# Selective scan: du times B computed token-major and turned into PSUM

## The edit

The dBu of 30 of the 32 states is made another way. TensorE turns du (delta times u) of a sequence once, so that tokens lie on the partitions (`du_turn`). For each state, ScalarE or GpSimd multiplies it by B as one scalar per partition (`scaled`), and TensorE turns the result back into one of three PSUM banks (`dBu`), which the scan reads. Only the pair 0 of sequence 0 is still made by a product on VectorE with spread B rows. The decay factors now lie in SBUF in a ring of four. No B rows are loaded from HBM, C rows have eight slots, and the loads of the second layer's weights wait for the memory that this takes. All orders are new: two of three size sums go to VectorE, the third sum and rounding come behind the last decay factors on ScalarE, all C products are GpSimd's, and the low parts of the second layer's weights go from GpSimd to VectorE.

```diff
-BANK_B = 4
-BANKS_DA = (5, 6, 7)
-SLOTS_B, SLOTS_C = 2, 4
+BANKS_G = (5, 6, 7)
+SLOTS_C = 8
+RING_DA, RING_G = 4, 4
+DIRECT = [(j, *n) for j, _, kind, *n in ORDERS["dve"] if kind == "dbu"]
+TURNED = [(j, n) for j in range(2) for n in range(NS) if (j, n // 2) not in DIRECT]
...
     "act": """
+        0.P.xproj 0.P.bcproj 0.P.decay 0.P.abs 1.P.xproj 0.P.exp 1.P.bcproj 0.P.ln 1.P.abs 0.P.b_turn 0.S.dA.0
+        0.S.dA.1 0.S.dA.2 1.P.exp 0.S.dA.3 0.S.scaled.3 1.P.ln 0.S.scaled.4 0.S.scaled.5 0.S.dA.4 0.S.scaled.6
...
+        1.S.dA.7 1.S.dA.8 1.S.scaled.9 1.S.scaled.10 0.S.ternary.1 0.A.turn.0 1.S.dA.9 1.S.dA.10 1.S.dA.11
+        0.A.ffn.0.0 0.A.ffn.0.1 1.S.dA.12 1.S.dA.13 0.A.high.0 0.A.ffn.0.2 0.A.ffn.0.3 1.S.dA.14 0.S.qkv
+        1.S.dA.15 0.A.ffn.0.4 0.A.ffn.0.5 0.A.high.1 0.S.sizes.2 0.A.ffn.0.6 0.A.ffn.0.7 0.S.ternary.2
...
     "pool": """
+        0.S.scaled.2 1.S.delta 0.S.prod.0 0.S.prod.1 0.S.scaled.11 0.S.prod.2 0.S.prod.3 0.S.prod.4 0.S.prod.5
+        0.S.prod.6 0.S.prod.7 1.S.scaled.7 1.S.prod.0 1.S.scaled.8 1.S.prod.1 1.S.prod.2 0.A.norm.0
+        1.S.scaled.11 1.S.scaled.12 1.S.scaled.13 1.S.prod.3 1.S.scaled.14 1.S.prod.4 1.S.scaled.15 1.S.prod.5
+        1.S.prod.6 1.S.prod.7 1.A.norm.0 0.A.norm.1 1.A.low.0 1.A.low.1 1.A.low.2 1.A.low.3 1.A.norm.1
...
-            elif kind == "dbu":
-                n, g = at[0], j * NP + at[0]
...
-                if which == "dve":
-                    eng.wait_ge(s_spread, B_SPREAD.index((j, n)) + 1)
-                    rows = b_ps
-                else:
-                    k = B_LOADED.index((j, n))
-                    eng.wait_ge(b_in[k % SLOTS_B], 16 * (k // SLOTS_B + 1))
-                    rows = bs[k % SLOTS_B][:]
-                eng.tensor_tensor(hs_slots[g % STATES], du[j][:].unsqueeze(1).broadcast_to([P, 2, DH, T]),
-                                  rows.unsqueeze(2).broadcast_to([P, 2, DH, T]), ALU.mult).then_inc(dbu.sem, 1)
+            elif kind == "scaled":
+                n, k = at[0], TURNED.index((j, at[0]))
...
+                if k >= RING_G:
+                    eng.wait_ge(s_turned, k - RING_G + 1)
+                for t in range(TT):
+                    dst, src, b = du_b[:, k % RING_G, t], du_tok[:, j, t], b_tok[:, j, t, n:n + 1]
+                    if which == "act":
+                        last = eng.activation(dst, src, ACT.Copy, scale=b)
+                    elif which == "pool":
+                        last = eng.tensor_scalar(dst, src, b, 1.0, ALU.mult, ALU.mult)
...
# VectorE, the scan of a state
+                    if (j, i) in TURNED:
+                        k = TURNED.index((j, i))
+                        dve.wait_ge(s_turned, k + 1)
...
+                        added = ps[BANKS_G[k % len(BANKS_G)]][:]
...
                     exa.wait(dve, j, i + 1)
-                    dve.tensor_tensor_scan(flat, dA[(j * NS + i) % len(dA)].rearrange("p h t -> p (h t)"), flat, 0.0,
+                    dve.tensor_tensor_scan(flat, dA[:, (j * NS + i) % RING_DA].rearrange("p h t -> p (h t)"), added, 0.0,
                                            ALU.mult, ALU.add).then_inc(scn.sem, 1)
# TensorE
+                elif kind == "dBu":
+                    k = TURNED.index((j, at[0]))
+                    pe.wait_ge(s_scaled, k + 1)
+                    if k >= len(BANKS_G):
+                        before, unit = TURNED[k - len(BANKS_G)]
+                        scn.wait(pe, before, unit + 1)
+                    pb = ps[BANKS_G[k % len(BANKS_G)]]
+                    for h in range(DH):
+                        for t in range(TT):
+                            last = nc.tensor.transpose(pb[:, h * T + t * P:h * T + (t + 1) * P],
+                                                       du_b[:, k % RING_G, t, h * P:(h + 1) * P], ident[:])
+                    last.then_inc(s_turned, 1)
```

More of the change, by code:

```diff
@@ L47 @@
     "pe": """
[L48 to L67, removed]
@@ L68 @@
-        1.C.ffn.1.3@6 1.C.ffn.1.4@4 1.C.ffn.1.5@1 0.C.down.1.0.3 0.C.down.1.1.0@6 1.C.ffn.1.6@4
-        1.C.ffn.1.7@5 0.C.down.1.1.1 0.C.down.1.1.2 0.C.down.1.1.3 1.C.down.1.0.0@3 1.C.down.1.0.1
-        1.C.down.1.0.2 1.C.down.1.0.3 1.C.down.1.1.0@0 1.C.down.1.1.1 1.C.down.1.1.2 1.C.down.1.1.3
+        0.P.xproj@0 0.P.bcproj@1 0.P.dtproj@2 0.P.b_turn@3 1.P.xproj@4 1.P.bcproj@0 1.P.dtproj@1 0.P.du_turn@4
+        0.S.spread.0@2 0.S.dBu.2 0.S.dBu.3 1.P.b_turn@0 0.S.dBu.4 0.S.dBu.5 0.S.dBu.6 0.S.dBu.7 1.P.du_turn@3
@@ new lines @@
+        0.S.sum.0@1 0.S.dBu.8 0.S.dBu.9 0.S.sum.1 0.S.dBu.10 0.S.dBu.11 0.S.dBu.12 0.S.dBu.13 0.S.dBu.14
+        0.S.sum.2 0.S.sum.3 0.S.sum.4 0.S.dBu.15 1.S.dBu.0 1.S.dBu.1 1.S.dBu.2 0.S.scales.0@4 0.S.sum.5
+        1.S.dBu.3 1.S.dBu.4 0.S.sum.6 1.S.dBu.5 0.S.sum.7 0.S.scales.1@2 1.S.sum.0@0 1.S.dBu.6 1.S.dBu.7
+        1.S.dBu.8 1.S.sum.1 1.S.dBu.9 1.S.dBu.10 0.A.turn.0@3 1.S.sum.2 0.A.ffn.0.0@4 1.S.dBu.11 1.S.dBu.12
+        0.A.ffn.0.1@2 1.S.sum.3 0.A.ffn.0.2@1 0.A.ffn.0.3@3 1.S.dBu.13 1.S.dBu.14 0.A.ffn.0.4@4 0.A.ffn.0.5@2
@@ new lines @@
+        1.S.dBu.15 0.A.ffn.0.6@1 0.A.ffn.0.7@5 1.S.sum.4 0.S.scales.2@3 1.S.sum.5 1.S.sum.6 1.S.sum.7
+        0.A.down.0.0.0@6 0.A.down.0.0.1 1.A.turn.0@7 0.A.down.0.0.2 0.A.down.0.0.3 0.A.down.0.1.0@4
+        0.A.down.0.1.1 0.A.down.0.1.2 0.A.down.0.1.3 1.A.ffn.0.0@2 1.A.ffn.0.1@3 1.A.ffn.0.2@1 1.A.ffn.0.3@5
+        0.B.turn.1@0 1.A.ffn.0.4@7 1.A.ffn.0.5@6 0.B.k@4 0.B.q@2 1.A.ffn.0.6@3 1.A.ffn.0.7@1 1.A.down.0.0.0@0
+        0.B.score.0@5,7,6,4 0.B.v@2 1.A.down.0.0.1 1.A.down.0.0.2 1.A.down.0.0.3 0.B.score.1@3,1,5,2
@@ new lines @@
+        1.A.down.0.1.0@7 1.A.down.0.1.1 1.A.down.0.1.2 1.A.down.0.1.3 0.B.score.2@6,0,7,4 0.B.ptrans.0.0@3
+        0.B.ptrans.0.1@1 1.B.turn.1@5 0.B.ptrans.0.2@2 0.B.ptrans.1.0@1 0.B.ptrans.1.1@3 1.B.k@5
+        0.B.ptrans.1.2@6 1.B.q@3 0.B.rd.0@0 0.B.ptrans.2.0@2 0.B.pv.0@1 1.B.score.0@6,5,3,7 0.B.ptrans.2.1@0
+        0.B.ptrans.2.2@1 0.B.ptrans.3.0@2 0.B.ptrans.3.1@4 0.B.ptrans.3.2@0 1.B.v@6 0.B.rd.1@1 0.B.pv.1@2
+        1.B.score.1@4,0,5,1 0.B.out_proj@2 1.B.score.2@3,6,7,2 1.B.ptrans.0.0@4 1.B.ptrans.0.1@0
@@ new lines @@
+        1.B.ptrans.0.2@5 1.B.ptrans.1.0@1 1.B.ptrans.1.1@3 1.B.ptrans.1.2@4 1.B.ptrans.2.0@0 1.B.ptrans.2.1@6
+        1.B.rd.0@3 1.B.ptrans.2.2@5 0.C.turn.2@1 1.B.pv.0@4 1.B.ptrans.3.0@7 1.B.ptrans.3.1@2 1.B.ptrans.3.2@3
+        0.C.ffn.1.0@1 0.C.ffn.1.1@0 1.B.pv.1@5 1.B.rd.1@6 0.C.ffn.1.2@7 0.C.ffn.1.3@2 1.B.out_proj@3
+        0.C.ffn.1.4@1 0.C.ffn.1.5@0 0.C.ffn.1.6@4 0.C.ffn.1.7@6 1.C.turn.2@5 0.C.down.1.0.0@7 0.C.down.1.0.1
+        1.C.ffn.1.0@2 1.C.ffn.1.1@3 1.C.ffn.1.2@1 1.C.ffn.1.3@5 1.C.ffn.1.4@0 1.C.ffn.1.5@4 1.C.ffn.1.6@6
@@ L71 @@
+        0.C.down.1.0.2 0.C.down.1.0.3 0.C.down.1.1.0@2 1.C.ffn.1.7@3 0.C.down.1.1.1 0.C.down.1.1.2
+        0.C.down.1.1.3 1.C.down.1.0.0@1 1.C.down.1.0.1 1.C.down.1.0.2 1.C.down.1.0.3 1.C.down.1.1.0@5
+        1.C.down.1.1.1 1.C.down.1.1.2 1.C.down.1.1.3
     """,
     "act": """
-        0.P.bcproj 0.P.xproj 0.P.decay 0.P.abs 0.P.exp 0.P.ln 1.P.xproj 0.P.b_turn 0.S.dA.0 0.S.dA.1 1.P.abs
-        1.P.relu 0.S.dA.2 0.S.dA.3 0.S.dA.4 1.P.bcproj 0.S.sizes.0 0.S.dA.5 1.P.exp 0.S.dA.6 0.S.dA.7
-        0.S.dA.8 0.S.dA.9 1.P.ln 0.S.sizes.1 0.S.dA.10 0.S.ternary.0 0.S.dA.11 0.S.dA.12 1.P.b_turn
@@ L99 @@
[L99 to L108, removed]
@@ L114 @@
[L114 to L118, removed]
@@ L119 @@
-        1.C.down.1.0 1.C.norm.3.0 1.C.aggr.3.0 1.C.eps.3.0 0.C.apply.3.1 1.C.apply.3.0 1.C.down.1.1
-        1.C.norm.3.1 1.C.aggr.3.1 1.C.eps.3.1 1.C.apply.3.1
+        0.P.relu 0.S.delta 1.P.relu 0.P.du_turn 0.S.dbu.0 0.S.state.0 0.S.state.1 0.S.state.2 0.S.state.3
+        0.S.state.4 0.S.state.5 0.S.state.6 0.S.state.7 0.S.state.8 0.S.state.9 0.S.state.10 0.S.state.11
+        0.S.sizes.0 0.S.state.12 0.S.state.13 0.S.state.14 0.S.state.15 1.S.state.0 1.S.state.1 1.S.state.2
+        1.S.state.3 0.S.scales.0 1.S.state.4 0.S.sizes.1 0.S.scales.1 0.A.norm.0 1.S.state.5 1.S.state.6
@@ new lines @@
+        1.S.state.7 0.A.aggr.0 0.A.eps.0 0.A.apply.0 1.S.state.8 0.A.turn.0 1.S.state.9 1.S.state.10
+        1.S.state.11 0.A.ffn.0.0 0.A.ffn.0.1 0.A.gate.0.0 0.A.gate.0.1 1.S.state.12 0.A.ffn.0.2 0.A.ffn.0.3
+        0.A.gate.0.2 1.S.state.13 0.A.gate.0.3 1.S.state.14 1.S.state.15 0.A.low.0 0.A.ffn.0.4 0.A.ffn.0.5
+        0.A.gate.0.4 0.A.gate.0.5 0.S.scales.2 0.A.ffn.0.6 0.A.low.1 0.A.ffn.0.7 1.A.norm.0 1.A.aggr.0 1.A.eps.0
+        0.A.gate.0.6 0.A.gate.0.7 1.A.apply.0 0.A.low.2 0.A.low.3 0.S.low 1.A.turn.0 0.A.down.0.0 0.A.down.0.1
@@ new lines @@
+        0.A.norm.1 0.A.aggr.1 0.A.eps.1 1.A.ffn.0.0 1.A.gate.0.0 1.A.ffn.0.1 0.A.apply.1 1.A.ffn.0.2
+        1.A.gate.0.1 1.A.gate.0.2 1.A.ffn.0.3 0.B.turn.1 1.A.ffn.0.4 1.A.gate.0.3 1.A.ffn.0.5 1.A.gate.0.4
+        1.A.gate.0.5 0.B.k 0.B.q 1.A.ffn.0.6 1.A.gate.0.6 1.A.ffn.0.7 1.A.gate.0.7 0.B.score.0.0 0.B.score.0.1
+        0.B.score.0.2 0.B.score.0.3 0.B.v 1.S.high2.1 0.B.score.1.0 0.B.score.1.1 0.B.score.1.2 1.A.down.0.0
```

(135 more changed lines are left out.)

110 lines of the change are left out of this document (51 added, 59 removed).

## The computation

```python
def reference(x, ...):                      # x: 16 sequences x 256 tokens x 256 channels, fp32
    # layer 0, "attention": selective scan, 16 states per channel
    x_dbl = x @ x_proj_w.T                  # delta_r (128), B (16), C (16) per token
    delta = softplus(delta_r @ dt_proj_w.T + dt_proj_b)
    dA  = exp(delta[..., None] * -exp(A_log))
    dBu = (delta * u)[..., None] * B[:, :, None, :]
    h_t = dA_t * h_{t-1} + dBu_t            # over the tokens
    y   = einsum('bdn,bn->bd', h_t, C_t) + u * D
    x = layernorm(x + y)
    # layer 0, feed-forward, weights rounded to {-1, 0, 1} * mean|W|
    x = layernorm(x + (silu(x @ wu.T) * (x @ wg.T)) @ wd.T)
    # layer 1: attention with a sliding window of 64, 16 heads; feed-forward with plain weights
    x = layernorm(x + attention(x))
    x = layernorm(x + (silu(x @ w_gate.T) * (x @ w_up.T)) @ w_down.T)
```

## Baseline

| | |
|---|---|
| median of 3 runs | 179.85 us (178.79 to 180.16) |
| span of the profiled execution, slowest core | 182.5 us (other cores from 173.7) |
| TensorE busy | 148.0 us, 81% |
| VectorE (DVE) busy | 140.6 us, 77% |
| ScalarE (ACT) busy | 120.8 us, 66% |
| GpSimd (POOL) busy | 92.1 us, 50% |
| HBM read | 13.94 MB |
| chain that ended last | TensorE 30% of the span, GpSimd 4%, ScalarE 3%, VectorE 2% |

### One profiled run, no edit

One profiled execution on the slowest core, in us unless ns is written; L12 is line 12 of the kernel. 1 busy time (PEld: TensorE's weight loads), 2 busy tenths in 40 slices (PEclk: granted clock), 3 DMA queues, 4 the chain that ended last, 5 costly groups with the idle time before them and its releaser, 6 DMA issues. The chain is left out here.

```text
span 182.5 us, 3388 instructions; the slowest of 8 cores (173.7 to 182.5 us)
## 1 busy us (share of the span) xinstructions
PE 148.0 (81%) x1170; PEld 128.4 (70%) x1170; DVE 140.6 (77%) x273; ACT 120.8 (66%) x315; POOL 92.1 (50%) x64
## 2 busy tenths in 40 slices
PE   7863294458488676599699999999999999999990
PEld 2442283258376674599698987886699899999990
DVE  0169798989999989876687987879984467547963
ACT  2288975979796996338746899869998422454300
POOL 7000999939999999516549593004510224050121
PEclk9999659655857999659999999999999999999997
...
GB/s 117 197 336 125 185 316 123 44 220 274 222 227 3 253 199 242 0 0 0 4 0 2 5 0 0 4 0 4 0 2 4 0 4 2 0 4 0 0 50 65
DMA packets 8672, 14.74 MB, mean 81 GB/s; under 512 B 784, under 2 KB 4560, under 8 KB 8656
## 3 DMA queue, kind: packets, MB, share of 16 engines
...
HBM read 13.94 MB, written 0.59 MB: 80 GB/s over the span
## 5 line engine op out<-in xcount | busy, mean ns | idle before, releaser
L717 ACT ACTIVATE ps<-delta,A_neg 128x255 f32<-128x255 f32 x64 | 27.2, 463 | 4.2 <-DVE hs L847 3.4
L847 DVE TENSOR_TENSOR_SCAN hs<-ps,hs 128x512 f32<-128x512 f32 x24 | 28.0, 1204 | 0.8 <-ACT ps L717 0.8
L786 ACT ACTIVATE P<-ps,nb 128x128 f32<-128x128 f32 (+1 forms) x64 | 24.5, 437 | 2.8 <-DVE nb L948 2.7
L1041 PE MATMUL ps<-ident,hs 128*128 128x128 f32 x96 | 17.7, 345 | 5.4 <-POOL hs L491 5.4
L491 POOL TENSOR_TENSOR hs<-hs,cs 128x1024 f32<-128x1024 f32 x8 | 18.9, 2366 | 3.5 <-DVE hs L847 3.2
L1041 PEld LDWEIGHTS ps<-ident,hs 128*128 128x128 f32 x96 | 15.0, 184 | 7.0 <-POOL hs L491 6.9
L898 DVE SCALAR_TENSOR_TENSOR th<-th,ps 128x256 f32<-128x256 f32 x32 | 13.0, 416 | 8.6 <-ACT gate L746 6.2
L663 POOL TENSOR_TENSOR rstd<-var_eps,half_neg 128x2 f32<-128x2 f32 (+1 forms) x10 | 6.5, 646 | 20.5 <-DVE var_eps L870 20.4
L482 POOL TENSOR_TENSOR hs<-du,bs 128x1024 f32<-128x1024 f32 x4 | 9.5, 2368 | 13.6 <-DMA bs<-bc_rows 13.6
L786 ACT ACTIVATION_READ_ACCUMULATOR P<-ps,nb 128x1 f32 x64 | 16.0, 250 | 0.0
L1065 PE MATMUL ps<-ident,b_tok 128*128 128x128 f32 x40 | 8.5, 352 | 8.7 <-DVE hs L482 5.3
...
## 6 DMA issues: line engine op xcount, KB each, us to landing
...
```

What stands on the lines that cost most here:

```text
L717: last = act.activation(dA[g % len(dA)][:, h, 1:], delta[j][:, h, 1:], ACT.Exp, scale=A_neg[:, h, i:i + 1])
L786: last = act.activation(dst, bank(j, "B", kind, b, part=r)[:, n * wid:(n + 1) * wid], ACT.Exp, bias=nb[:, j, q, g, r, m:m + 1], accum_out= ...
L847: dve.tensor_tensor_scan(flat, dA[(j * NS + i) % len(dA)].rearrange("p h t -> p (h t)"), flat, 0.0, ALU.mult, ALU.add).then_inc(scn.sem, 1)
L1041: last = nc.tensor.matmul(y[:, t * D + h * P:t * D + (h + 1) * P], hs_slots[(j * NP + n) % STATES][:, m, h, t * P:(t + 1) * P], ident[:], ...
```

## A guess before measuring

The scan stage was bound by its engines, ScalarE becoming fullest; then TensorE's full block only moves. ScalarE's 2.4 us at best and small gains, against the later rounding, net some 2 us off 179.85: 177.8 us, range 171.5 to 183.

## Measured

Run time went up by 2.8%.

The changed kernel takes 184.62 us (median of 5 runs, 184.31 to 185.82) and the kernel before 180.11 us (178.79 to 180.18): a ratio of 1.028, with a 95% interval of 1.023 to 1.033. It is slower by 2.8%.

A forecast was written before the change was run, and what follows sets the result against it.

The forecast's parts named there:

- The loads by engine: Busy time while the scans run, 12 to 76.5 us: ScalarE 62.1 us and fullest, VectorE 52.5, GpSimd 52.8, TensorE 56.5.
- the starting point: Last scan, which began at 75.2 us: cannot come much earlier, as ScalarE allows about 2.4 us at best.
- what comes behind the last scan: Behind the last scan: one C product less, no late B rows add a little; third weight sum and rounding delay the down projection.
- only move: TensorE's block, 90 to 176 us, busy 85.0 of 86 at full clock: gains only what makes it start earlier.
- The strongest way to the other side: ScalarE waits for turned slots, 62 us taking 67; rounding delays the block 3 to 4 us: 183.5 us; slower chance 0.26.
- the added turns: TensorE while the scans run: 88 more turns at 0.18 us, 56.5 us in all, which may lift its clock.
- the better clock: TensorE: more turns may lift its clock from 0.77, adding a little in the first feed-forward pass.

## Review

### Why the prediction was wrong

**What was forecast.** 177.8 us, in a range of 171.5 to 183, and faster with a chance of 0.5. The kernel takes 184.62 us in place of 180.11: outside the range and on the other side.

**The main cause.** ScalarE is full (from 14 to 83 us on the slowest core), through the scans and the rounding behind them, and sets the pace of both. The change gives it 21 of the 30 scalings of du by B, 42 passes that keep it busy for 18.9 us, and takes 9 us off VectorE, which brings no scan forward. With half of the work of those scalings left out (8.4 us of ScalarE), the kernel took 177.55 us, 7 us less, and the last scan started at 65.2 us in place of 72.9. The same load put on the kernel before, with nothing else of the change, moved its last scan from 72.0 to 81.3 us, and its time from 183.49 us (179.50 to 185.23) to 189.41.

**The loads by engine: right.** From 12 to 76.5 us the sums gave ScalarE 62.1 us and it measured 62.22 of 64.5; VectorE 52.5, measured 51.83. For ScalarE the close match says that it is full and little more, as its work runs on past the window: on core 2 the third sum of sizes, booked outside, ran inside it, at 73.4 to 75.4 us. TensorE and GpSimd were set too high (56.5 and 52.8, measured 50.15 and 46.77), and both had time to spare. ScalarE was named as the engine that would be fullest, and it was.

**The first step that failed: the starting point.** The prediction took the last scan's start at 75.2 us, let ScalarE bring it forward by 2.4 us, and subtracted the net gain of 2 us from the median of 179.85. The 75.2 us belong to the slowest core, with a span of 182.5 us, of one execution. On the other seven cores of that execution the last scan started at 68.5 to 73.1 us. In the runs of the changed kernel the measured time lies 1.8 us above the longest span (184.62 with 182.8), so by the same step a span of 182.5 us answers to an execution of about 184.3 us, not of 180. The start of 72.7 us on that core afterwards is just the forecast 2.4 us better; but cores at 68.5 and 68.7 before went to 72.6 and 72.8, some 4 us worse. The sum of ScalarE's work puts the last scan at 72.8 us on every core (measured 72.9 at the median), and that had to be set against a typical core, not against the latest. The median core of the kernel before took 175.1 us in 21 other executions; with the change it takes 182.1.

**The second step that failed: what comes behind the last scan.** The prediction let the block that TensorE fills from the first down projection on "only move", and booked all the rest behind the last scan as 0.4 us lost. The very core from which it was read, which began its last scan 2.4 us earlier, ended at 182.4 us in place of 182.5. Its first down projection came 7.9 us behind the last scan where it had come 7.2, as it waited for ScalarE's third rounding, and the block took 97.0 us in place of 95.3. At the median of the cores these are 1.9 and 1.6 us. The clock has the larger part of the second: in the changed kernel five of eight cores fall to half clock near the start of the block and take 96.9 to 97.3 us, the three at full clock 95.7 to 96.1, and in the kernel before none falls. A second profile of the changed kernel has the same split (five cores at 96.7 to 97.1 us, three at 95.5 to 96.0).

**The strongest way to the other side: near the outcome.** It said that ScalarE would lose more in waits and that the third rounding would hold up the down projection, for 183.5 us. ScalarE had almost no waits at all (0.3 us for scans), being full was enough. The down projection did come later, by 2.8 us at the median; but with the third size sum and rounding cut to a sixteenth it started 3.0 us earlier and the kernel still took 185.10 us, since TensorE then waited 2.2 us for the norm of sequence 1, which follows the last scan. That the time came out near 183.5 us is in part luck: the waits in this account did not come.

**TensorE: the added turns cost nothing.** With 90 of the 120 new turns left out, the kernel took 184.88 us. The granted clock while the scans run did rise, from 0.77 to 0.84 on the slowest cores of the two profiles; with those turns left out it was 0.74 to 0.79 there and the last scan started at 72.6 us all the same, so the better clock gave nothing back.

**What stays open.** Some 0.3 to 0.8 us of the block's growth are there at full clock too; the low parts of the second layer's weights went from GpSimd to VectorE in that stretch, and whether they are the cause was not tried. Why some cores lose their clock and others do not, with nearly the same wait before, is not shown. And the new orders have a rival's share that no run separates from ScalarE's: TensorE now turns the norm of sequence 1 behind 8 of 32 down projection matmuls, where all 32 came first, and at that turn (82.0 us, 82.2 before) it has 3 to 4 us more left to do. A kernel with all 32 first again and an early rounding would show how much of the loss that order is.
